# The softmax shares of an attention moved to GpSimd, with a drain of its own order

**Trace summary.** How to read it: one execution, slowest core, us unless ns; L and a number is a source line. 1 busy time by engine, 2 the same in 40 slices (tenths; PEclk the granted TensorE clock), 3 DMA queues, 4 the chain that set the end, 5 groups by cost and what they waited for, 6 DMA issues and landing times.

```text
span 357.9 us, 9240 instructions
## 1 busy us (share of the span) xinstructions
PE 266.9 (75%) x3429; PEld 217.2 (61%) x3429; DVE 245.8 (69%) x675; ACT 155.8 (44%) x358; POOL 206.2 (58%) x192
## 2 busy tenths in 40 slices
PE   1887956965999999998650111389999989989890
PEld 0655835744677676766420000279999988989890
DVE  3796583599899999999637777644656749557330
ACT  2276905223354453534114800316657647557350
POOL 4739742443575766755100470333988898898753
PEclk9988975996799999999655555559999999999997
DMA  7991000080010000000009540014273766736122
GB/s 245 376 383 52 3 0 0 13 343 3 16 33 17 17 29 15 31 18 30 19 15 296 196 142 25 16 46 144 29 263 51 253 145 178 264 49 197 19 33 29
DMA packets 24738, 36.09 MB, mean 101 GB/s; under 512 B 1921, under 2 KB 19329, under 8 KB 24577
## 3 DMA queue, kind: packets, MB, share of 16 engines
q1 hardware_dynamic: 21632, 31.45, 25.4%
q0 software_dynamic: 3072, 4.20, 7.0%
HBM read 29.35 MB, written 6.29 MB: 100 GB/s over the span
## 4 chain that ended last, share of the span: by engine, by line
PE 41%; DVE 34%; issue 11%; POOL 4%; ACT 3%; DMA 2%; DVEq 1%; SPq 1%; POOLq 0%; ACTq 0%
PE bank L1570 10%; PE bank L1562 8%; PE bank L1415 5%; PE bank L1454 4%; DVE CTX L1142 4%; PE bank L1323 3%; DVE CTX L1263 3%; DVE X L1058 3%; POOL W2l L610 2%; DVE X L1037 2%; PE bank L1333 2%; DVE X L1047 2%; DVE mx L1043 2%; PE bank L1444 2%; DVE X L1033 2%
## 5 line engine op out<-in xcount | busy, mean ns | idle before, releaser
L610 POOL TENSOR_TENSOR W2l<-V,W2h 128x1024 fp32r<-128x1024 f32 x16 | 42.0, 2629 | 0.0
L570 POOL TENSOR_TENSOR X<-X,cf 128x512 f32<-128x512 f32 x16 | 16.6, 1039 | 41.7 <-DVE X L1037 37.6
L1562 PE MATMUL bank<-XETf,CTX 128*128 128x256 f32 x128 | 39.7, 393 | 0.1
L1570 PE MATMUL bank<-W2h,rounded 128*128 128x256 f32 x128 | 37.0, 289 | 3.8 <-POOL W2l L610 3.4
L1562 PE MATMUL bank<-rounded,W1h 128*128 128x256 f32 x128 | 38.8, 385 | 0.0
L640 POOL DMA_INDIRECT out<-CTX,IDX x16 | 28.5, 1780 | 14.6 <-DVE CTX L1263 12.4
L1570 PE MATMUL bank<-W2l,rounded 128*128 128x256 f32 x128 | 35.9, 280 | 0.0
L1570 PE MATMUL bank<-W2h,HMl 128*128 128x256 f32 x128 | 35.8, 280 | 0.0
L1454 PE MATMUL bank<-w_o,AT 128*128 128x264 f32 x64 | 26.0, 497 | 12.4 <-DVE X L1062 7.8
L1415 PE MATMUL bank<-rounded,XTh 128*128 128x512 f32 (+1 forms) x128 | 32.4, 379 | 0.8 <-issue 0.8
L804 ACT ACTIVATE bank<-bank,cols 128x256 f32<-128x256 f32 x64 | 26.0, 444 | 15.6 <-PE bank L1562 13.1
(11 more groups left out here) (211 smaller groups left out, 748.9 us busy)
## 6 DMA issues: line engine op xcount, KB each, us to landing
CTX<-in_w SPq DMA_DIRECT2D x16, 512.0 KB, 6.8
V<-in_w SPq DMA_DIRECT2D x8, 1024.0 KB, 5.7
CTX<-in_ctx SPq DMA_DIRECT2D x4, 1024.0 KB, 11.9
X<-in_x SPq DMA_DIRECT2D x4, 512.0 KB, 6.8
out<-RES SPq DMA_DIRECT2D x16, 128.0 KB, 1.7
normed_rows<-RES SPq DMA_DIRECT2D x4, 512.0 KB, 2.9
CTX<-in_b SPq DMA_DIRECT2D x1, 1024.0 KB, 9.4
V<-in_w_qkv SPq DMA_DIRECT2D x1, 768.0 KB, 13.3
```

The lines of the kernel that those rows point to most:

```text
L610: nc.gpsimd.tensor_tensor(W2l[:, f, :], W2[:, j, f, :], W2h[:, f, :].bitcast(F32), ALU.subtract).then_inc(w2l_ready, 1)
L1562: last = nc.tensor.matmul(bank[f // 2][:, (f % 2) * CAP:(f % 2 + 1) * CAP], w[:, f * P:(f + 1) * P], x, start=k == 0, stop=k == len(passes ...
L1570: last = nc.tensor.matmul(bank[4 + h][:, 0:D], x[:, f, h * P:(h + 1) * P], w[:, f, :], start=f == 0 and k == 0, stop=f == FC - 1 and k == ...
```

**Timings so far.**

- time, median of 3 (lowest to highest): 359.77 us (357.16 to 360.76)
- profiled execution: its own time, its span: 359.73 us, 357.9 us
- mean granted TensorE clock: 0.856
- busy share of the span: TensorE, VectorE, ScalarE, GpSimd: 75%, 69%, 44%, 58%
- busy in 145 to 170 us (25 us of steady attention): same engines: 22.89, 23.16, 10.27, 15.06 us
- busy in 170 to 188 us (18 us, the drain): same engines: 10.93, 9.18, 2.91, 2.37 us

**Computes.**

```python
x = x + xattn(layernorm(x), ctx)      # rmsnorm, @ W_in.T + b_in, plus a running sum over the context
x = x + attn(layernorm(x))
x = x + ffn(layernorm(x))             # 8 experts, each takes its 256 best tokens

def attn(x):
    xn = x * rsqrt(mean(x * x) + EPS) * norm_w
    q, k, v = (heads(xn @ W.T + b) for W, b in ((Wq, bq), (Wk, bk), (Wv, bv)))
    scores = where(causal, -inf, q @ k.T * 0.25)
    out = softmax(scores) @ v
    return xn + out @ Wo.T + bo
```

**Change tried.** The exponentials get two buffers, `SC[0]` and `SC[1]`, taken in turn by the tiles. The multiplication by the reciprocal sums goes from VectorE to GpSimd for the tiles 0 to 13 and stays on VectorE for the last two. In a step of VectorE the sums and their reciprocal come first, then `x2` of tile n-4 (before: n-3, at the end of the step), then the transpose of the shares and the statistics of x2. From step 16 on VectorE and TensorE have an order of their own, and the two parts of the last tile's heads are added on VectorE. In the first layer some squares of the context on ScalarE, one copy and four multiplications by gains on GpSimd stand at other places.

```diff
@@ -172,11 +172,11 @@
         XTh = sb("XTh", [P, DC, P], F32R)
         XTl = sb("XTl", [P, DC, P], F32R)
 
-        QK, QKT0, KE, SC, ST, QKT1 = (X[:, t:t + n, :].rearrange("p t d -> p (t d)")
-                                      for t, n in ((0, 2), (2, 2), (4, 2), (8, 2), (10, 2), (12, 2)))
+        QK, QKT0, KE, SC0, ST, QKT1, SC1 = (X[:, t:t + n, :].rearrange("p t d -> p (t d)")
+                                      for t, n in ((0, 2), (2, 2), (4, 2), (8, 2), (10, 2), (12, 2), (14, 2)))
         QKT = [b.rearrange("p (a b s) -> p a b s", a=2, b=NP) for b in (QKT0, QKT1)]
         KE = KE.rearrange("p (n h s) -> p n h s", n=NP, h=2)
-        SC = SC.rearrange("p (h s) -> p h s", h=NH)
+        SC = [b.rearrange("p (h s) -> p h s", h=NH) for b in (SC0, SC1)]
         ST = ST.rearrange("p (h s) -> p h s", h=NH)
         V = sb("V", [P, NT, D])
         VB = sb("VB", [P, 4, D])
@@ -544,10 +544,11 @@
                 nc.gpsimd.tensor_copy(bo_all[:, c, :], col("bo", c).broadcast_to([P, P])).then_inc(bv_ready, 1)
             pool.wait_ge(g_ready, 1)
             all_blocks(range(0, H8))
-            gains(range(H8, NT))
+            gains(range(H8, 3 * QT))
             for c in range(DC):
                 pool.wait_ge(wh_ready, c + 1)
                 nc.gpsimd.tensor_tensor(wl_qkv[:, c, 0:3 * D], w_qkv[:, c, :], wh_qkv[:, c, 0:3 * D].bitcast(F32), ALU.subtract).then_inc(wl_ready, 1)
+            gains(range(3 * QT, NT))
             all_blocks(range(H8, NT))
             pool.wait_ge(a_taken, NT)
             pool.wait_ge(s_late, 16)
@@ -580,8 +581,15 @@
                     pool.wait_ge(o_done, t)
                 nc.gpsimd.tensor_tensor(AT[:, :, :].rearrange("p c q -> p (c q)"), head_parts[:, 0, :], head_parts[:, 1, :], ALU.add).then_inc(at_ready, 1)
 
+            def shares(t, j):
+
+                pool.wait_ge(share_step, 3 * t + 2)
+                nc.gpsimd.tensor_tensor(SC[j][:, :, :], SC[j][:, :, :], ssum[:, :].unsqueeze(2).broadcast_to([P, NH, S]), ALU.mult).then_inc(share_step, 1)
+
             def step(n, j):
-                if live(n - 3):
+                if not isinstance(n, int) or 2 <= n < NT:
+                    shares(n - 2, j % 2)
+                if live(n - 3) and not (isinstance(n, int) and n == NT + 2):
                     values_out(n - 3)
                 if live(n):
                     spread(n, j)
@@ -690,10 +698,10 @@
                 nc.scalar.activation(w_in[:, c, :], w_in[:, c, :], ACT.Copy, scale=col("g_res", c)).then_inc(win_ready, 1)
             for n in range(NT):
                 rows_turned(n)
-                if n == H8:
+                if n == H8 + 2:
                     act.wait_ge(g_done, 1)
                     nc.scalar.activation(G[:, :], bank[6][:, :], ACT.Copy).then_inc(g_ready, 1)
-                if 4 <= n < 12:
+                if 4 <= n < 10:
                     for k in range(2):
                         power_of(2 * (n - 4) + k)
                 if n in (H8 + 4, H8 + 5):
@@ -708,6 +716,8 @@
                     scaled(n - H8 - 2)
             scaled(H8 - 2)
             scaled(H8 - 1)
+            for n in range(3 * QT, NT):
+                power_of(n)
 
             def normed(t, j):
                 if later(t, 2):
@@ -729,10 +739,10 @@
                 nc.scalar.activation(VB[:, j, :], bank[3][:, 0:D], ACT.Copy)
                 nc.scalar.activation(token_part[:, t, :], bank[3][:, D:D + NX], ACT.Copy).then_inc(v_ready, 1)
 
-            def exps(t):
+            def exps(t, j):
 
                 act.wait_ge(sc_ready, t + 1)
-                nc.scalar.activation(SC[:, :, :], SC[:, :, :], ACT.Exp).then_inc(ex_ready, 1)
+                nc.scalar.activation(SC[j][:, :, :], SC[j][:, :, :], ACT.Exp).then_inc(ex_ready, 1)
 
             def outputs(t):
 
@@ -741,7 +751,7 @@
                     act.wait_ge(at_ready, t)
                 for k in range(2):
                     by_head = bank[5 + k][:, 0:2 * D // 2].rearrange("p (c b r q) -> p c b r q", c=DC, b=2, r=2)
-                    for r in range(2):
+                    for r in range(1 if isinstance(t, int) and t == NT - 1 else 2):
                         to = head_parts[:, r, :].rearrange("p (c b k q) -> p c b k q", c=DC, b=2, k=2)[:, :, :, k, :]
                         last = nc.scalar.activation(to, by_head[:, :, :, r, :], ACT.Copy, scale=f32c("in_half")[:, r:r + 1])
                 last.then_inc(parts_ready, 1)
@@ -766,7 +776,7 @@
                 if live(n + 2):
                     normed(n + 2, j % 2)
                 if live(n - 1):
-                    exps(n - 1)
+                    exps(n - 1, (j + 1) % 2)
                 if isinstance(n, int) and n == 3:
                     act.wait_ge(norm_a, 2)
 
@@ -1036,30 +1046,33 @@
                 dve.wait_ge(qk_ready, t + 1)
                 nc.vector.transpose(QKT[j % 2][:, :, :, :].rearrange("p a b c -> p (a b c)"), QK[:, :]).then_inc(qkt_ready, 1)
 
-            def scores(t):
+            def scores(t, j):
 
                 dve.wait_ge(s_done, t + 1)
                 s3 = bank[4][:, :].rearrange("p (h k) -> p h k", h=NH)
                 nc.vector.tensor_reduce(mx[:, :], s3, AX_X, ALU.max).then_inc(mx_ready, 1)
-                if later(t, 1):
-                    dve.wait_ge(st_ready, t)
+                if later(t, 2):
+                    dve.wait_ge(st_ready, t - 1)
                 dve.wait_ge(mx_ready, t + 1)
-                nc.vector.tensor_tensor(SC[:, :, :], s3, mx[:, :].unsqueeze(2).broadcast_to([P, NH, S]), ALU.subtract).then_inc(sc_ready, 1)
-
-            def sums(t):
+                nc.vector.tensor_tensor(SC[j][:, :, :], s3, mx[:, :].unsqueeze(2).broadcast_to([P, NH, S]), ALU.subtract).then_inc(sc_ready, 1)
+
+            def sums(t, j):
                 dve.wait_ge(ex_ready, t + 1)
-                nc.vector.reduce_sum(ssum[:, :], SC[:, :, :], AX_X).then_inc(share_step, 1)
-
-            def shares(t):
-
+                nc.vector.reduce_sum(ssum[:, :], SC[j][:, :, :], AX_X).then_inc(share_step, 1)
                 dve.wait_ge(share_step, 3 * t + 1)
                 nc.vector.reciprocal(ssum[:, :], ssum[:, :]).then_inc(share_step, 1)
+
+            def last_shares(t, j):
+
                 dve.wait_ge(share_step, 3 * t + 2)
-                nc.vector.tensor_tensor(SC[:, :, :], SC[:, :, :], ssum[:, :].unsqueeze(2).broadcast_to([P, NH, S]), ALU.mult).then_inc(share_step, 1)
+                nc.vector.tensor_tensor(SC[j][:, :, :], SC[j][:, :, :], ssum[:, :].unsqueeze(2).broadcast_to([P, NH, S]), ALU.mult).then_inc(share_step, 1)
+
+            def shares_turned(t, j):
+
                 if later(t, 1):
                     dve.wait_ge(pv_done, t)
                 dve.wait_ge(share_step, 3 * t + 3)
-                nc.vector.transpose(ST[:, :, :].rearrange("p h q -> p (h q)"), SC[:, :, :].rearrange("p h k -> p (h k)")).then_inc(st_ready, 1)
+                nc.vector.transpose(ST[:, :, :].rearrange("p h q -> p (h q)"), SC[j][:, :, :].rearrange("p h k -> p (h k)")).then_inc(st_ready, 1)
 
             def x2(t):
                 dve.wait_ge(o_done, t + 1)
@@ -1083,21 +1096,57 @@
                 dve.wait_ge(logit_bias, 1)
                 then(nc.vector.tensor_tensor(logit[:, :, :], logit[:, :, :], bank[1][:, 0:NE].unsqueeze(1).broadcast_to([P, NT, NE]), ALU.add))
 
+            def last_steps(n):
+
+                if n == NT:
+                    x2(n - 4)
+                if live(n - 2):
+                    sums(n - 2, n % 2)
+                    last_shares(n - 2, n % 2)
+                    shares_turned(n - 2, n % 2)
+                if live(n - 1):
+                    scores(n - 1, (n - 1) % 2)
+                if n == NT:
+                    moments_of_x2(n - 4)
+                else:
+                    if n == NT + 3:
+                        values_added(NT - 1)
+                    if live(n - 4):
+                        x2(n - 4)
+                        moments_of_x2(n - 4)
+                if n == NT + 2:
+                    token_logits()
+
+            def values_added(t):
+
+                dve.wait_ge(parts_ready, t + 1)
+                dve.wait_ge(pv_done, t + 1)
+                dve.wait_ge(o_done, t)
+                for k in range(2):
+                    to, even = (b.rearrange("p (c b k q) -> p c b k q", c=DC, b=2, k=2)[:, :, :, k, :]
+                                for b in (AT[:, :, :].rearrange("p c q -> p (c q)"), head_parts[:, 0, :]))
+                    odd = bank[5 + k][:, 0:2 * D // 2].rearrange("p (c b r q) -> p c b r q", c=DC, b=2, r=2)[:, :, :, 1, :]
+                    last = nc.vector.scalar_tensor_tensor(to, odd, f32c("in_half")[:, 1:2], even, ALU.mult, ALU.add)
+                last.then_inc(at_ready, 1)
+
             def step(n, j):
+                if isinstance(n, int) and n >= NT:
+                    last_steps(n)
+                    return
                 if live(n - 2):
-                    sums(n - 2)
+                    sums(n - 2, j % 2)
```

(35 more changed lines are left out.)

**Predicted.** Steady attention was taken as bound by VectorE before, by a ring through GpSimd after: 359.8 + 11 (thirteen longer steps) - 4 (drain) = 367 us. Forecast 366 us, 356 to 373 us in 8 of 10 cases.

**Outcome.** The edit cost 2.3% of the run time.

The kernel after takes 366.98 us (365.99 to 367.98, 4 runs), against 359.05 us (357.16 to 360.76, 4 runs) before: ratio 1.0228, 95% interval 1.0179 to 1.0277. Its profiled execution took 367.11 us with a span of 365.3 us, 7.4 us more than before.

A forecast was written before the change was run, and what follows sets the result against it.

The forecast's parts named there:

- The ring: Steady attention: multiplication, transpose of the shares, statistics, queries, spread, residual, multiplication; 7.15 us, 0.87 more than now, about +11 us over thirteen steps.
- The cost of the multiplication on GpSimd: Steady attention: estimated from the spread, which writes the same 128x512, at 1.04 us, with 0.07 us to hand over.
- The other side: Steady attention: GpSimd runs residual and multiplication faster, ring closes within today's step, only drain counts; about 355 us; faster by over 1%: 0.18.
- The drain: End of the kernel: x2 out of the way, tile 14's output moved, last addition on VectorE; together about -4 us.
- The part for x2 out of the way of the last sums: Drain: the last sums no longer stand behind x2, before which VectorE idled 1.72 us; saves about 1.4 us.
- The 2.4 us for the output of tile 14: Drain: its two halves, 1.22 us each, no longer stand ahead of and between the mixing of tile 15; saves about 2.4 us.
- the 0.5 us for the last addition on VectorE: Drain: last addition on VectorE in place of ScalarE's second half and GpSimd; saves perhaps 0.5 us.
- The first layer: First layer: the moved squares and gains count as nothing.
- the statistics inside the ring: Steady attention: the statistics, now inside the ring, have 0.42 us, of which some 0.35 us counts since neighbours overlap.
- the step of before as VectorE's alone: Steady attention before: bound by VectorE, whose operations follow one another with almost no gap; one step takes 6.28 us.

**Why the prediction was right in the main, and where two terms missed.**

The main cause of the slowdown is that the multiplication on GpSimd closed a ring through two engines that is longer than the step of before. The step went from 6.27 us to 7.16 in the last steps, which are unrolled, and to about 7.29 in the loop ahead of them; with the multiplication back on VectorE it was 6.58 to 6.65 (356.88 us), and with it still on GpSimd but the residual ahead of the spread, 6.63 to 6.70 (359.44 us). From the queries of tile 2 to those of tile 15 the kernel after took 11.8 us more than before. With the multiplication back on VectorE 3.0 of them were left, and none with VectorE's old order put back as well.

- **The ring.** The prediction set multiplication, transpose, statistics, queries, spread, residual and again multiplication in a ring of 7.15 us, from starts in the trace of before. Measured: 7.15 to 7.16 where steps are unrolled, 7.25 to 7.30 inside a turn of the loop, 11.8 us over 13 steps against 11 forecast. Moving the residual ahead of the spread, which takes it out of the ring, cut the time from 366.98 to 359.44 us (ratio to the kernel before 1.0228 and 1.0032).
- **The cost of the multiplication on GpSimd.** It was taken as the spread's 1.04 us and measured 1.05. On VectorE it takes 0.84 us on average in steady steps (the run with the multiplication put back). The Trainium skill, page "GPSIMD Engine Reference", section "Engine selection", puts such two-input operations on VectorE and calls GpSimd about twice as slow; here it is 1.05 to 0.84 us, 1.25 times, or 1.5 times the 0.69 us that VectorE takes where no GpSimd operation is under way, and the measurement decides. The price of the operation was 0.2 us, that of its place in the queue some 0.5 us a step.
- **The other side.** The prediction named a faster residual and multiplication beside an idler VectorE as the way to a faster kernel. Neither came: 0.74 us per residual operation before and after. Only the addition of the head parts got faster, 1.00 to 0.72 us on average, and it is not in the ring.
- **The drain, -4 us forecast, -2.2 us measured: the term that was mis-sized.** The part for x2 out of the way of the last sums (1.4 us) came and more: from the last queries to the last transpose of the shares it is 9.95 us instead of 12.13, 2.2 us less. The 2.4 us for the output of tile 14, and with them the 0.5 us for the last addition on VectorE, came to nothing: from the last transpose to the last x2 it is 9.02 us, before 9.00. The output was moved from one side of the mixing to the other, but the last addition writes the buffer AT that this output reads, and VectorE has x2, statistics and the logits to do ahead of it. With the output put back ahead of the mixing the kernel took 366.31 us, ratio 1.0226 against 1.0228. There the last output began 1.50 us after the mixing, before 2.10, so the addition on VectorE is worth its 0.5 us at that place, but the drain as a whole was only 0.2 us shorter for it (8.80 us from the last transpose to the last x2).
- **The first layer, put at nothing.** The attention starts 2.9 us sooner; before, ScalarE had waited 3.3 us for G with squares queued behind it, though which of the moves gave the time was not tried apart. These moves alone made the kernel before 0.4 to 2.7 us faster. This miss and that of the drain have opposite signs, so the total, 366 us forecast and 366.98 measured, is closer than its terms by luck.
- **What the prediction did not see.** It priced the statistics inside the ring at 0.35 us (measured 0.31) but not that the new order on VectorE would cost something without the ring too. With the multiplication on VectorE the step stayed 0.33 us above 6.27; x2 put back alone left it there (356.79 us, ratio to the kernel before 0.992), the statistics put back as well brought 6.25 to 6.32 (353.56 us, ratio to the kernel before 0.9896, interval 0.9835 to 0.9957). The prediction took the step of before as VectorE's alone. By the traces GpSimd's residual is in it too: VectorE's multiplication begins while the residual still runs, is held, and ends 0.55 us after it. The way round from transpose over spread, residual and multiplication to the next transpose is 6.27 us before and 6.60 with the statistics behind the transpose, which is the step measured in each. No run took the residual out of it, so this cause is read from the traces and not tested. What is left of the gain at 353.56 us fits the earlier start and the shorter drain without the loss in the steps.

**What to carry to other kernels.**

Before an operation is given to an engine with idle time, follow that engine's own program order: what stands ahead of the operation in its queue, and what that waits for, becomes part of the loop. Add up the starts around the ring and compare the sum with the step of today, since the busy share (GpSimd had 15.06 us in 25) says nothing about it. Two engines can also hold each other without a semaphore between them: a duration that grows with the time the other engine's operation still has to run is the sign. When an order is turned round a single buffer, see who still reads the buffer: the work may only change sides and end at the same time.

**What the runs showed of the hardware.**

GpSimd's 128x256 addition of the head parts takes 0.72 us on average where it runs beside VectorE's transpose (kernel after) and 1.00 us where it begins beside VectorE's multiplication (before, and with the multiplication put back). These are its groups from 122 to 160 us, before and after (busy us, mean ns of one | idle before):

```profile
L581 POOL TENSOR_TENSOR AT<-head_parts 128x256 f32<-128x256 f32 x6 | 6.0, 998 | 0.8 <-POOL RES L562 0.5
```

```profile
L582 POOL TENSOR_TENSOR AT<-head_parts 128x256 f32<-128x256 f32 x6 | 4.3, 724 | 0.0
```

The Trainium skill, page "GPSIMD Engine Reference", section "Specifications", says that GpSimd shares its SBUF interfaces with VectorE and that VectorE instructions with two SBUF inputs contend for them; the multiplication has two, the transpose one, and the trace agrees, with 0.27 us.

The traces show a rule of who waits: the one that begins second. VectorE's 128x512 multiplication takes 0.69 us where no GpSimd operation is under way at its start. Where one is, it takes longer by what that one still has to run, less 0.14 us: 0.79 us with 0.24 to run, 0.83 with 0.28, 0.99 with 0.44, and 1.14 with 0.58, in the drain of the kernel before, where GpSimd's addition had begun 0.14 us sooner and kept its 0.72. The addition in its turn takes 1.06 us where the multiplication begins first and has 0.47 us to run.

TensorE's granted clock was 1.00 in one of two neighbouring steps of the kernel after and 0.81 in the next (columns: us of the stretch, busy by engine, clock, DMA share, GB/s):

```profile
core 0: us, PE busy (x) PEld busy (x) DVE busy (x) ACT busy (x) POOL busy (x), PEclk, DMA share, GB/s
151.16:158.32 7.16, 5.64 (x142) 3.96 (x132) 5.15 (x10) 2.61 (x8) 4.93 (x7) 1.00 0.06 21
158.32:165.46 7.14, 6.02 (x139) 4.36 (x140) 5.15 (x10) 2.63 (x9) 4.91 (x6) 0.81 0.07 23
```

Its two levels are 2.4 and 1.2 GHz; the second step had both, and the same four products of queries and keys took 1.20 us in the first and 2.02 us in the second. In the step ahead of the fall TensorE was busy 5.64 of 7.16 us. The lower clock left the period at 7.14 us: while the ring sets the step, TensorE is not on the path.
